# One tile at a time instead of pairs, and the first tiles' bias passes moved forward

### What does this kernel compute?

```python
all_embed = jnp.concatenate([users_emb_w[users], items_emb_w[items]], axis=1)   # 2048 x 64
h = jax.nn.relu(all_embed @ w1.T + b1)                                          # 2048 x 128
h = jax.nn.relu(h @ w2.T + b2)                                                  # 2048 x 128
cross = jax.nn.one_hot(items, NUM_ITEMS, dtype=h.dtype)
head_in = jnp.concatenate([cross, h], axis=1)                                   # 2048 x (1250 + 128)
return jax.nn.sigmoid(head_in @ w_head.T + b_head)                              # 2048 x 1250
```

### What does the change do?

All steps now run on one tile. The groups are gone; the buffers are half as wide; layer 1, layer 2 and the ReLUs work on 128 columns in place of 256. The order of every engine is rewritten: on PE one turn of the loop does tile t's head with the first layer of tile t+1 behind the bias pass, the second layer of t+1 behind the high pass, and the transpose of tile t+2 ahead of the low pass. In the opening, the bias passes of tiles 0 and 1 stand around the first tile's layer 1. ACT no longer waits for the pair list; it issues the two layer biases first and the head's weights third. The head bias is split on 10 partitions of 125 numbers.

```diff
-    BP = 125
+    BP = 10
...
-    groups = [(0, 1), (1, 1)] + [(t, PAIR) for t in range(PAIR, TILES, PAIR)]
-    GROUPS = len(groups)
...
-            split_h2(1)
             split_emb(2)
-            add_rows(0)
             copy_embT(2)
-            split_h2(2)
-            split_emb(3)
-            add_rows(1)
-            for g in range(2, GROUPS):
-                t = groups[g][0]
-                if t >= 3:
-                    add_rows(t - 1)
-                if g + 1 < GROUPS:
-                    copy_embT(g + 1)
-                add_rows(t)
-                if g + 1 < GROUPS:
-                    split_h2(g + 1)
-                if g + 2 < GROUPS:
-                    split_emb(g + 2)
+            split_h2(1)
+            for t in range(1, TILES):
+                add_rows(t - 1)
+                if t + 2 < TILES:
+                    split_emb(t + 2)
+                    copy_embT(t + 2)
+                if t + 1 < TILES:
+                    split_h2(t + 1)
...
-            act.wait_ge(s_idx, 16)
-            act.dma_start(w_hid_f[:], w_hiddenT).then_inc(s_hidden, 16)
             act.dma_start(b1_sb[:], b1.rearrange("(p a) -> p a", a=1)).then_inc(s_b12, 16)
             act.dma_start(b2_sb[:], b2.rearrange("(p a) -> p a", a=1)).then_inc(s_b12, 16)
+            act.dma_start(w_hid_f[:], w_hiddenT).then_inc(s_hidden, 16)
...
+            for t in range(1, TILES):
+                if t + 1 < TILES:
+                    relu_1(t + 1)
+                    relu_2(t + 1)
+                sigmoid(t - 1)
...
+            transpose(0)
+
             pe.wait_ge(s_const, 4)
             pe.wait_ge(s_bias_row, 32)
             bias_pass(0)
+            pe.wait_ge(s_w1_parts, 2)
+            layer_1(0)
+            bias_pass(1)
+            pe.wait_ge(s_w2, 16)
+            layer_2(0)
+            transpose(1)
+            hi_pass(0)
+            layer_1(1)
             pe.wait_ge(s_hid_lo, 1)
+            hi_lo_pass(0)
             layer_2(1)
+            transpose(2)
+            lo_pass(0)
+            for t in range(1, LAST):
+                if t >= SLOTS:
+                    bias_pass(t)
+                layer_1(t + 1)
+                hi_pass(t)
+                layer_2(t + 1)
+                hi_lo_pass(t)
+                if t + 2 < TILES:
+                    transpose(t + 2)
+                lo_pass(t)
+            last_head(LAST)
```

More of the change, by code:

```diff
@@ L9 @@
 IN_FLIGHT = 4
-PAIR = 2
 WARM = 6
@@ L77, in rec_head_kernel @@
         warm_pe = sb("warm_pe", [P, BANK], F32)
[L79 to L84, removed]
+        emb = sb("emb", [P, 2 * K1], F32)
+        embT = sb("embT", [2 * K1, P], F32R)
+        h1T = sb("h1T", [H1, P], F32)
+        h2T_f = sb("h2T_f", [H2, P], F32)
+        h2T_hi = [sb(f"h2T_hi{s}", [H2, P], F32R) for s in range(SLOTS)]
+        h2T_lo = [sb(f"h2T_lo{s}", [H2, P], F32R) for s in range(SLOTS)]
         acc = [psum(f"acc{s}", [P, BANKS * BANK], F32) for s in range(SLOTS)]
@@ L122, in rec_head_kernel, with embedding @@
         s_last_prob = sem("s_last_prob")
[L124 to L131, removed]
+        def embedding(t):
+            return rows[:, t * ROW:t * ROW + K1]
         def logits(t, c=0, n=N):
@@ L309, in _, with transpose, layer_1, layer_2 @@
         def _(pe):
[L310 to L332, removed]
+            def transpose(t):
+                pe.wait_ge(s_emb, t + 1)
+                nc.tensor.transpose(ps_x[:, 0:P], emb[:], ident[:]).then_inc(s_xT, 1)
+            def layer_1(t):
+                pe.wait_ge(s_embT, t + 1)
+                if t >= 1:
+                    pe.wait_ge(s_h2, t)
+                nc.tensor.matmul(ps_h[:, 0:P], w1T_hi[:], embT[:], start=True, stop=False)
+                nc.tensor.matmul(ps_h[:, 0:P], w1T_lo[:], embT[:], start=False, stop=True).then_inc(s_l1, 1)
+            def layer_2(t):
+                pe.wait_ge(s_h1, t + 1)
+                nc.tensor.matmul(ps_h[:, P:2 * P], w2T_sb[:], h1T[:], start=True, stop=True).then_inc(s_l2, 1)
             def one_pass(t, h, w, first, end):
@@ L373, in _ @@
             pe.wait_ge(s_ident, 1)
-            transposes(0)
-            pe.wait_ge(s_w1_parts, 2)
-            layer_1(0)
-            pe.wait_ge(s_w2, 16)
-            layer_2(0)
-            transposes(1)
-            layer_1(1)
+            transpose(0)
             pe.wait_ge(s_const, 4)
```

115 lines of the change are left out of this document (40 added, 75 removed).

### What does the profiler show before the change?

How to read it: one execution, slowest core, us unless ns; L and a number is a source line. 1 busy time by engine, 2 the same in 40 slices (tenths; PEclk the granted TensorE clock), 3 DMA queues, 4 the chain that set the end, 5 groups by cost and what they waited for, 6 DMA issues and landing times.

```text
span 71.6 us, 741 instructions
## 1 busy us (share of the span) xinstructions
PE 56.4 (79%) x256; PEld 42.8 (60%) x256; DVE 37.8 (53%) x64; ACT 32.9 (46%) x48; POOL 31.2 (44%) x38
## 2 busy tenths in 40 slices
PE   1999703669999189999999999999993899997000
PEld 1434102458886077887788788788781778885000
DVE  3720525030590396495496686859731964859100
ACT  0073400253027408739556575592691177367700
POOL 3477768687786868777686581000000000000000
PEclk9999997555899999999999999999999999999995
DMA  0199899999898999899999999999999708268593
GB/s 1 30 260 249 265 366 379 306 247 275 305 269 230 363 370 321 257 367 343 311 422 415 423 419 415 419 422 426 420 415 406 282 17 357 89 268 355 226 378 114
DMA packets 6681, 21.85 MB, mean 305 GB/s; under 512 B 1686, under 2 KB 2326, under 8 KB 6678
## 3 DMA queue, kind: packets, MB, share of 16 engines
q0 software_dynamic: 2816, 10.77, 44.8%
q1 hardware_dynamic: 3430, 10.40, 36.4%
q10 hardware_dynamic: 432, 0.64, 3.0%
HBM read 11.56 MB, written 10.24 MB: 304 GB/s over the span
## 4 chain that ended last, share of the span: by engine, by line
POOL 40%; DMA 20%; issue 15%; PE 11%; ACT 3%; DVE 3%; POOLq 2%; ACTq 1%; DVEq 0%
POOL rows L170 20%; POOL rows L174 20%; DMA rows<-user_rows,idx 17%; PE acc L336 9%; DMA idx<-pairs 3%; DVE rows L226 2%; ACT rows L285 2%; POOLq L48 2%; ACT rows L306 1%; PE ps_h L331 1%; ACTq L48 1%; PE ps_x L313 1%; DVE emb L211 0%; DVE emb L209 0%; PE ps_h L324 0%
## 5 line engine op out<-in xcount | busy, mean ns | idle before, releaser
L285 ACT ACTIVATE rows<-rows 128x1250 f32<-128x1250 f32 x15 | 18.7, 1250 | 15.9 <-DVE rows L226 15.9
L226 DVE TENSOR_TENSOR rows<-acc,rows 128x1250 f32<-128x1250 f32 x15 | 21.9, 1458 | 5.8 <-PE acc L336 5.8
L170 POOL DMA_INDIRECT rows<-item_rows,idx x16 | 15.2, 951 | 6.4 <-issue 4.3
L174 POOL DMA_INDIRECT rows<-user_rows,idx x16 | 15.3, 955 | 4.9 <-issue 4.9
L336 PE MATMUL acc<-w_hid_hi,h2T_hi 128*128 128x512 f32 (+1 forms) x45 | 13.3, 405 | 0.0
L336 PE MATMUL acc<-bias_parts,bias_sel 128*128 128x512 f32 (+1 forms) x45 | 11.6, 369 | 0.0
L336 PE MATMUL acc<-w_hid_lo,h2T_hi 128*128 128x512 f32 (+1 forms) x45 | 11.3, 359 | 0.0
L336 PE MATMUL acc<-w_hid_hi,h2T_lo 128*128 128x512 f32 (+1 forms) x45 | 11.0, 353 | 0.0
L221 DVE TENSOR_TENSOR h2T_lo<-h2T_f,h2T_hi 128x256 fp32r<-128x256 f32 (+1 forms) x9 | 3.6, 404 | 11.6 <-ACT h2T_f L281 11.6
L336 PEld LDWEIGHTS acc<-w_hid_hi,h2T_hi 128*128 128x128 f32 x45 | 8.2, 199 | 1.1
L313 PE MATMUL ps_x<-ident,emb 128*128 128x128 f32 x16 | 3.6, 295 | 6.2 <-DVE emb L211 6.2
(11 more groups left out here) (36 smaller groups left out, 35.6 us busy)
## 6 DMA issues: line engine op xcount, KB each, us to landing
probs<-rows SPq DMA_DIRECT2D x15, 625.0 KB, 6.2
w_hid_f<-w_hiddenT ACTq DMA_DIRECT2D x1, 625.0 KB, 4.1
probs<-rows SPq DMA_DIRECT2D x2, 256.0 KB, 3.3
rows<-item_rows,idx POOLq DMA_INDIRECT x16, 5.7
rows<-user_rows,idx POOLq DMA_INDIRECT x16, 5.6
probs<-rows SPq DMA_DIRECT2D x1, 113.0 KB, 3.0
w1T_f<-w1T SPq DMA_DIRECT2D x2, 32.0 KB, 2.2
w2T_sb<-w2T SPq DMA_DIRECT2D x1, 64.0 KB, 4.0
```

The lines of the kernel that those rows point to most:

```text
L170: nc.gpsimd.indirect_dma_start(out=rows[:, at + UD:at + ROW], out_offset=None, in_=item_rows, in_offset=bass.IndirectOffsetOnAxis(ap=idx[: ...
L174: nc.gpsimd.indirect_dma_start(out=rows[:, at:at + UD], out_offset=None, in_=user_rows, in_offset=bass.IndirectOffsetOnAxis(ap=idx[:, 2 * ...
L226: nc.vector.tensor_tensor(logits(t), acc[t % SLOTS][:, 0:N], logits(t), ALU.add).then_inc(s_sum, 1)
L285: nc.scalar.activation(logits(t), logits(t), ACT.Sigmoid).then_inc(s_prob, 1)
```

### How fast was the old version?

| | before |
|---|---|
| median of 3 runs | 74.25 us (73.58 to 74.98) |
| the profiled execution | 73.59 us |
| its span, first to last instruction | 71.6 us |
| PE busy | 56.4 us (79%) |
| DVE busy | 37.8 us (53%) |
| ACT busy | 32.9 us (46%) |
| POOL busy | 31.2 us (44%) |
| transfers | 21.85 MB, 305 GB/s over the span |

### What was expected?

Bound by the chain from the last gather to add 14, set by middle pace, opening and pair costs. Add 1 at 21.1 plus 13 x 3.0 gives 60.1, 3.4 us earlier: 70.2, or 70.8 us by the median, range 69.6 to 74.0.

### What happened to the run time?

Change in run time: -5.4%.

The changed kernel takes **69.86 us** (median of four executions, 69.62 to 70.26) where the kernel before, run beside it, takes 74.62 (73.58 to 75.13, with those shown above among them): a ratio of 0.9456, interval 0.9342 to 0.9571. The profiled execution took 69.67 us, its span is 67.9 and its mean granted clock 0.989, where the one before had 73.59, 71.6 and 0.937.

A forecast was written before the change was run, and what follows sets the result against it.

The forecast's parts named there:

- five us in place of 8.9 behind the last landing: Kernel's end: the last gather frees only tile 15's split, so add 14 comes 5.0 us after the landing, not 8.9.
- The steady turn: PE's loop per tile: passes, transpose, layers and a ReLU wait sum to 3.0 us, bounds 2.82 and 3.29.
- Rival 1: Layers on 128 columns: short matmuls cost as much as long ones, 3.29 a turn, 74.0 or 74.6 us; chance 0.16.
- The opening: PE's start with moved bias passes: add 0 at about 18.3, 1.3 us earlier, and add 1 at 21.1.
- The clock falls as before: Opening: same idle time before 11.37 lowers the clock; it rises some 3.7 us earlier, before 15.4.
- some tenths, taken as 0: Loads on ACT's queue: weights third moves 640 kB by less than a us, an effect of some tenths, counted as 0.
- Rival 3: Opening: the clock rises no earlier, adds 0 and 1 are 1.2 later, time 71.4 to 72.1; chance 0.08.
- the sum: Whole kernel: add 14 at 60.1 in place of 63.50, 3.4 us earlier, carried over to the execution time.
- Thirteen turns of 3.0 from add 1: Middle: from add 1 at 21.1, 13 x 3.0 us leads to add 14 at 60.1.
- Rival 2: Gathers land 2.3 us later as more outputs go ahead: add 14 at 61.9, time 72.0 to 72.6; chance 0.14.
- Rival 4: Transfer queues: outputs win outright and gathers starve, landing at 60.0, add 14 at 65.0, slower by 2%; chance 0.10.

The follow-up runs named there:

- a_oldopen: Changed kernel with PE's old order at the start, no bias passes between tile 0's transpose and its layers; 70.52 us, ratio 0.9497.
- a_fill2: Changed kernel with PE's old opening order plus one float32 product of 384 columns of zeros where each bias pass had been moved; 69.86 us.
- a_defer6: Changed kernel, but tile t's output is held until the gather of tile t + 6 (at most the last) has landed; 69.53 us, ratio 0.935.

### Why was the prediction right?

**The end: right, a bit too dear.** The step "five us in place of 8.9 behind the last landing" measured 4.33: 0.03 to the split (taken as 0.5 from the kernel before, where DVE stood idle from the landing at 54.64 to 55.13; why is not shown), 0.67 to the transpose, 0.78 to add 13, 2.85 to add 14. The landing moved by 0.96, inside the 0 to 2.3 that was left open, where 0 was taken. 63.50 + 0.96 - (8.86 - 4.33) = 59.93.

**The steady turn: right.** 3.0 forecast, 2.95 measured. Transpose 0.11 as forecast; the high pass with its new wait for ReLU 1 adds 0.05 to 0.57 (0.08 forecast); layer 2 is 0.33 (0.28). Layer 1 is 0.18 for its two matmuls (0.07 + 0.11), where I took 0.23 from the low-clock row. By the 81 ns a matmul of the Trainium skill, "TensorE: Matmul & The Clock Gate", section "Back-to-back issue gap", it was an estimated 0.16: the trace stands nearer to that page than to my row. Rival 1 (short matmuls cost as much as long ones) is refuted.

**The opening: the step that failed.** "The clock falls as before" is wrong: in the profiled execution it was at full speed from 5 us to 66.4. I had put the fall down to the idle time ahead of the first transpose and let the passes only bring the rise forward; a_oldopen and a_fill2 show that the thin stretch behind the transpose is what decides it there. Also "some tenths, taken as 0" for the loads was too little: tile 0 landed 2.3 us earlier. Some of that is luck of the execution, since with the new load order it landed anywhere from 8.40 to 9.65 in the traces here, and at 10.27 and 10.74 with the old. Add 0 came at 16.15 where 18.3 was forecast. Add 1 followed 2.81 later (forecast 2.8), without the first pair's stall; no wait of PE between 22 and 26 is left. Rival 3's price was a little short: 1.4 us more on 18.3 is 19.7, not 19.5.

**The middle: missing from the sum.** "Thirteen turns of 3.0 from add 1" left no room for a wait. From add 1 (18.96) to add 14 it took 40.97 us, 2.6 more than 13 x 2.95. The rows for it stood in the prediction: transfers full at 419 GB/s at the old pace. Rival 2 had the mechanism, outputs ahead of gathers, but put it at the last landing and not at tiles 7 to 10. An opening 2.1 us better than forecast (18.3 against 16.15), and a middle 2.6 longer, cancel to within 0.5; the turn's 0.05 a tile over 13 tiles is the rest.

So the sum, 3.4 us earlier at add 14, met 3.57 in part by two errors of opposite sign. They are not independent: what the opening gains beyond the transfers' pace is handed to the gathers, as a_oldopen shows from the other side. That the number came out so close is luck to that extent. The end's gate was the part that counted, and the prediction had it. Rival 4 (gathers starve, landing at 60.0) did not come: no kernel's last landing was past 56.91.

### What carries over to other kernels?

Ask first which part of a change stands behind the last transfer: here one wait for a tile that was not needed yet cost about 4 us when it was put back, a third of it through the clock, while 3 us at the start were worth about 0.6, which is not clear of noise. A faster opening meets the transfers earlier: compare bytes per tile at the measured rate (3.14 us) with the new turn (2.95) before you count turns. And to keep the clock, try work that has no inputs to wait for in the gaps of a stretch in which PE has little to do; products of zeros did as well here as useful work.

### What was not expected of the hardware?

- The clock fell without one long wait: 1.19, 0.48, 0.61 and 0.70 us of idle time with short matmuls between (a_oldopen), and did not where the waits were 1.66 and 0.70 (a_fill2).
- A product of float32 zeros, 1250 columns, took 2.26 us, a bias pass of the same columns in the rounded format 0.81.
- The rate of 415 to 418 GB/s holds for gathers and outputs mixed, and 408 for outputs alone (a_defer6 from 57 us on).
